# The second attention of a two-layer vision tower: keys, queries and values evicted as one block, context halves in one instruction, probability scaling and variance on GpSimd

**Profile.** How to read it: one execution, slowest core, us unless ns; L and a number is a source line. 1 busy time by engine, 2 the same in 40 slices (tenths; PEclk the granted TensorE clock), 3 DMA queues, 4 the chain that set the end, 5 groups by cost and what they waited for, 6 DMA issues and landing times. The chain is left out here.

```text
span 1230.8 us, 46564 instructions
## 1 busy us (share of the span) xinstructions
PE 1009.0 (82%) x16982; PEld 900.9 (73%) x16982; DVE 828.0 (67%) x2436; ACT 634.5 (52%) x1743; POOL 585.5 (48%) x780
## 2 busy tenths in 40 slices
PE   2899999985999898978943899899556899999960
PEld 1777777764999887977842788788445889999950
DVE  3788888864777565655623788888567777777643
ACT  2465666553324444444511777677430867777631
POOL 4788888860001465655652333333201456555552
PEclk9999999985999999999986555555555999999995
DMA  5011111104002344355332000000061555543235
GB/s 189 18 43 40 39 39 39 39 15 140 24 23 83 100 104 104 60 146 154 56 53 84 20 27 24 24 23 20 18 208 41 144 148 124 120 121 53 48 51 162
DMA packets 61298, 91.32 MB, mean 74 GB/s; under 512 B 9725, under 2 KB 46047, under 8 KB 60592
## 3 DMA queue, kind: packets, MB, share of 16 engines
q1 hardware_dynamic: 44288, 66.18, 16.9%
q0 software_dynamic: 16896, 23.60, 11.2%
HBM read 68.72 MB, written 23.92 MB: 75 GB/s over the span
## 5 line engine op out<-in xcount | busy, mean ns | idle before, releaser
L851 PE MATMUL m_bank<-m_xt_hl,m_w_hl 128*128 128x128 f16 x4080 | 260.6, 221 | 3.8 <-DVE m_xt_hl L1243 3.8
L851 PEld LDWEIGHTS m_bank<-m_xt_hl,m_w_hl 128*128 128x128 f16 x4080 | 246.0, 99 | 8.7 <-DVE m_xt_hl L1243 3.2
L861 PE MATMUL m_bank<-m_w_hl,m_hid_hl 128*128 128x256 f16 x1740 | 210.1, 275 | 3.6 <-DVE m_y L1236 1.5
L1037 POOL DMA_INDIRECT sum<-m_y,m_y_rows x86 | 142.2, 1653 | 95.6 <-DMA sum<-m_y,m_y_rows 84.2
L861 PEld LDWEIGHTS m_bank<-m_w_hl,m_hid_hl 128*128 128x128 f16 x1740 | 167.9, 99 | 23.2 <-DVE m_hid_hl L1218 1.9
L1023 POOL DMA_INDIRECT m_x<-x,m_idx x88 | 92.9, 1056 | 107.0 <-PE m_bank L842 84.2
L1218 DVE TENSOR_TENSOR m_hid_hl<-m_hidden,m_hid_hl 128x256 f16<-128x256 f32 x290 | 120.2, 424 | 23.2 <-ACT m_hid_hl L962 17.9
L956 ACT ACTIVATE m_hidden<-m_bank,m_b 128x128 f32<-128x128 f32 x328 | 100.1, 375 | 54.6 <-PE m_bank L851 49.2
L962 ACT ACTIVATE m_hid_hl<-m_hidden 128x256 f16<-128x256 f32 x208 | 86.4, 423 | 50.7 <-PE m_bank L861 45.3
L1243 DVE TENSOR_TENSOR m_xt_hl<-m_bank,m_xt_hl 128x256 f16<-128x256 f32 x87 | 36.8, 423 | 92.3 <-ACT m_xt_hl L944 92.1
L944 ACT ACTIVATE m_xt_hl<-m_bank 128x256 f16<-128x256 f32 x87 | 33.8, 389 | 114.9 <-PE m_bank L851 77.1
(11 more groups left out here) (267 smaller groups left out, 2305.5 us busy)
## 6 DMA issues: line engine op xcount, KB each, us to landing
plan_w_stage<-experts SPq DMA_DIRECT2D x56, 256.0 KB, 3.8
plan_w_stage<-experts SPq DMA_DIRECT2D x32, 384.0 KB, 3.5
a_x_in<-patches SPq DMA_DIRECT2D x32, 216.0 KB, 4.9
x<-a_h SPq DMA_DIRECT2D x128, 37.0 KB
m_rows_in<-x SPq DMA_DIRECT2D x6, 640.0 KB, 6.6
sum<-x SPq DMA_DIRECT2D x1, 2496.0 KB
sum<-m_rows_in SPq DMA_DIRECT2D x19, 128.0 KB
a_x<-sum SPq DMA_DIRECT2D x64, 37.0 KB
```

The source lines that it names most:

```text
L851: ins = nc.tensor.matmul(psH[k % NB][:, z, mm], up_w(b, a, z, c, 2 * k + mm), xt[:, r, c], start=i == 0, stop=i == 3 * DC - 1)
L861: ins = nc.tensor.matmul(psY, hid_hl[:, a, m], down_w(b, z, m), start=m == 0 and (a, z) == (0, 0), stop=m == HC - 1 and a == 1)
L1037: nc.gpsimd.indirect_dma_start(out=acc_rows, out_offset=bass.IndirectOffsetOnAxis(ap=y_rows[:, b:b + 1], axis=0), in_=y[:, b], in_offset=N ...
```

**Old kernel.**

| what | value |
|---|---|
| median of three runs | 1238.16 us |
| the profiled execution | 1232.56 us, span 1230.8 us |
| PE (matmul) busy over the span | 1009.0 us (82%) |
| DVE (VectorE) busy | 828.0 us (67%) |
| ACT (ScalarE) busy | 634.5 us (52%) |
| POOL (GpSimd) busy | 585.5 us (48%) |
| second attention, the residual sum of line 1744 | 32 times, first at 691.5 us, last at 884.3 us |

**Reference program.**

```python
def _L1_attn_ref(h_t, W_DQ, b_DQ, W_UQ, b_UQ, W_DKV, b_DKV, W_UK, b_UK, W_UV, b_UV, W_QR, b_QR, W_KR, b_KR, W_O, b_O):
    c_q = h_t @ W_DQ + b_DQ
    c_kv = h_t @ W_DKV + b_DKV
    q_c = (c_q @ W_UQ + b_UQ).reshape(b, s, N_HEADS, D_K).transpose(0, 2, 1, 3)
    k_c = (c_kv @ W_UK + b_UK).reshape(b, s, N_HEADS, D_K).transpose(0, 2, 1, 3)
    v_c = (c_kv @ W_UV + b_UV).reshape(b, s, N_HEADS, D_K).transpose(0, 2, 1, 3)
    q_r = (c_q @ W_QR + b_QR).reshape(b, s, N_HEADS, D_HR).transpose(0, 2, 1, 3)
    k_r = (h_t @ W_KR + b_KR)[:, None, :, :]
    ...
    q = jnp.concatenate([q_c, q_r], axis=-1)
    k = jnp.concatenate([k_c, k_r], axis=-1)
    attn = jax.nn.softmax(jnp.einsum('bhsd,bhtd->bhst', q, k) * scale, axis=-1)
    o = jnp.einsum('bhst,bhtd->bhsd', attn, v_c)
    return o.transpose(0, 2, 1, 3).reshape(b, s, N_HEADS * D_K) @ W_O + b_O
h = _layernorm(h + _L0_ffn_ref(...))
h = _layernorm(h + _L1_attn_ref(h, ...))
```

**Modification.** Queries, key parts and values come out of PSUM in one instruction each on ScalarE and VectorE (a 128 x 106 block `cat_hl`) where there were three. For this the latent weights are padded to 128 columns, the latent bias enters as a matmul of its own with a row of ones, the query matmul contracts over 128 rows where it had 33 (zero weights in the rest), and the score matmul over 97 where it had 65. The two halves of the mixed context lie in two neighbouring PSUM banks and are evicted by one instruction per engine; their bias is folded into the output bias ahead of the loop. The scaling of the probabilities by the reciprocal row sum moves from VectorE to GpSimd. Adding epsilon to the variances moves there as well, and the first and second norm of a step share one addition, one power and one shift instruction on two columns. The shift stands first in VectorE's step, where the two shifts stood behind the low parts of context and latents.

```diff
-    QK = DL + DR + 1
     CAT = 2 * DL + DR
+    QK = CAT + 1
...
-        var_eps = sb("var_eps", [128, 1])
-        rstd = sb("rstd", [128, 1])
-        shift = sb("shift", [128, 1])
...
+        var_eps = sb("var_eps", [128, 2])
+        rstd = sb("rstd", [128, 2, 2])
+        shift = sb("shift", [128, 2, 2])
...
         h2_bias = sb("h2_bias", [128, 4, D])
         ht_hl = sb("ht_hl", [128, 2, 2, DC, 128], F16)
-        k_hl = sb("k_hl", [QK, 4, 2, PAIR], F16)
-        c_hl = sb("c_hl", [TOP + DL + 1, 2, 2, PAIR], F16)
-        v_hl = sb("v_hl", [128, 4, 2, DL], F16)
...
+        psMX = ps("psMX", [128, 2, 512])
+        psM = psMX[:, 0]
+        psX = psMX[:, 1, 0:D].rearrange("p (c n) -> p c n", c=DC)
...
-        psM = ps("psM", [128, 512])
-
-        psA = [t[:, 0:DC * SEQ].rearrange("p (c q) -> p c q", c=DC) for t in (psM[:], psX[:].rearrange("p c n -> p (c n)"))]
+
+        psA = psMX[:, :, 0:DC * SEQ].rearrange("p i (c q) -> p i c q", c=DC)
...
+        def both(st, skew):
+
+            now = st.active(skew), st.active(skew + 6)
+            p, b, _, _ = st.item(skew if now[0] else skew + 6)
+            return any(now), slice(0 if now[0] else 1, 2 if now[1] else 1), b, p if now[0] else p + 6
...
-            sp.wait_ge(S("zeroed"), 5)
+            sp.wait_ge(S("x_zeroed"), 1)
...
-                products(psC.rearrange("p (i q) -> p i q", i=2), lambda a, c: w_cat_hl[:, a, c], by_image, DC)
+                nc.tensor.matmul(psC, b_cat_hl[:], ones[:], start=True, stop=False)
+                products(psC.rearrange("p (i q) -> p i q", i=2), lambda a, c: w_cat_hl[:, a, c], by_image, DC, first=False)
...
-                    ins = products(psQ[h // 4][:, :, h % 4], lambda a, c: m_hl[TOP:TOP + DL + 1, a, h],
-                                   lambda a, c: c_hl[TOP:TOP + DL + 1, b, a].rearrange("r (i q) -> r i q", i=2), 1)
+                    ins = products(psQ[h // 4][:, :, h % 4], lambda a, c: m_hl[:, a, h],
+                                   lambda a, c: cat_hl[:, b4, a, 0:PAIR].rearrange("r (i q) -> r i q", i=2), 1)
...
-                            ins = nc.tensor.matmul(psA[i][32 * j:32 * j + 32, c], v_hl[rows, b4, z], pt_hl[rows, a, h],
+                            ins = nc.tensor.matmul(psA[32 * j:32 * j + 32, i, c], cat_hl[rows, b4, z, PAIR:], pt_hl[rows, a, h],
...
-                    for i in range(2):
-                        act.wait_ge(S("mixed"), 2 * p + 1 + i)
-                        nc.scalar.activation(ctx_hl[:, 0, :, i, 0:SEQ], psA[i], ACT.Identity, bias=b_kv_ws[:, 0:1]).then_inc(S("ctx_high"), 1)
+                    act.wait_ge(S("mixed"), p + 1)
+                    nc.scalar.activation(ctx_hl[:, 0, :, :, 0:SEQ].rearrange("p c i q -> p i c q"), psA, ACT.Copy).then_inc(S("ctx_high"), 1)
...
-                    wait(act, S("q"), 2 * (p - 1))
-                    wait(act, S("mixed"), 2 * (p - 3))
-                    nc.scalar.activation(k_hl[0:TOP, b4, 0], psC[0:TOP], ACT.Identity, bias=b_cat_ws[0:TOP, 0:1])
-                    nc.scalar.activation(c_hl[TOP:CAT, b, 0], psC[TOP:CAT], ACT.Identity, bias=b_cat_ws[TOP:CAT, 0:1])
-                    nc.scalar.activation(v_hl[:, b4, 0], psV, ACT.Copy).then_inc(S("latent_high"), 1)
+                    wait(act, S("mixed"), p - 3)
+                    nc.scalar.activation(cat_hl[:, b4, 0], psCV[:], ACT.Copy).then_inc(S("latent_high"), 1)
...
-                    act.wait_ge(S("shift2"), p + 1)
+                    act.wait_ge(S("shift"), p + 7)
                     wait(act, S(f"h3_out{b}"), 32 * hp)
-                    nc.scalar.activation(h3[:, b], r[:], ACT.Identity, scale=rstd2[:, 0:1], bias=shift2[:, 0:1]).then_inc(S("h3"), 1)
+                    nc.scalar.activation(h3[:, b], r[:], ACT.Identity, scale=rstd[:, b, 1:2], bias=shift[:, b, 1:2]).then_inc(S("h3"), 1)
...
-            for t, v in ((p_hl, 0.0), (ctx_hl, 0.0), (x, 0.0), (half_power, -0.5), (q_wide, 0.0)):
-                nc.gpsimd.memset(t[:], v).then_inc(S("zeroed"), 1)
-            pool.wait_ge(S("zeroed"), 5)
+            nc.gpsimd.memset(x[:], 0.0).then_inc(S("x_zeroed"), 1)
+            for t in (m_hl, p_hl, ctx_hl, q_wide):
+                nc.gpsimd.memset(t[:], 0.0).then_inc(S("zeroed"), 1)
+            nc.gpsimd.memset(half_power[:], -0.5).then_inc(S("powers"), 1)
+            nc.gpsimd.memset(eps[:], EPS).then_inc(S("powers"), 1)
...
-                if st.active(7):
-                    p, b, _, _ = st.item(7)
-                    pool.wait_ge(S("var_eps2"), p + 1)
-                    wait(pool, S("h3"), p)
-                    nc.gpsimd.tensor_tensor(rstd2[:], var_eps2[:], half_power[:], ALU.pow).then_inc(S("rstd2"), 1)
-                if st.active(1):
-                    p, b, _, b4 = st.item(1)
-                    pool.wait_ge(S("var_eps"), p + 1)
-                    wait(pool, S("h2"), p)
-                    nc.gpsimd.tensor_tensor(rstd[:], var_eps[:], half_power[:], ALU.pow).then_inc(S("rstd"), 1)
+                if st.active(5):
+                    p, b, _, _ = st.item(5)
+                    flat = prob[:, b].rearrange("r t i k -> r (t i) k")
+                    pool.wait_ge(S("row_inv"), p + 1)
+                    nc.gpsimd.tensor_tensor(flat, flat, row_inv[:].unsqueeze(2).broadcast_to([TRIO, 6, SEQ]), ALU.mult).then_inc(S("prob"), 1)
+                some, which, b, n = both(st, 1)
+                if some:
+                    if st.active(7):
+                        p, _, _, _ = st.item(7)
+                        wait(pool, S("h3"), p - 1)
+                        pool.wait_ge(S("moments2"), p + 1)
+                    if st.active(1):
+                        p, _, _, _ = st.item(1)
+                        wait(pool, S("h2"), p - 1)
+                        pool.wait_ge(S("moments"), p + 1)
+                    nc.gpsimd.tensor_tensor(var_eps[:, which], moments[:, b, which, 1], eps[:, which], ALU.add).then_inc(S("var_eps"), 1)
+                    pool.wait_ge(S("var_eps"), n + 1)
+                    nc.gpsimd.tensor_tensor(rstd[:, b, which], var_eps[:, which], half_power[:, which], ALU.pow).then_inc(S("rstd"), 1)
...
             def step(st):
+                some, which, b, n = both(st, 2)
+                if some:
+                    dve.wait_ge(S("rstd"), n + 1)
+                    nc.vector.scalar_tensor_tensor(shift[:, b, which], moments[:, b, which, 0], -1.0, rstd[:, b, which], ALU.mult, ALU.mult).then_inc(S("shift"), 1)
                 if st.active(7):
                     p, b, _, _ = st.item(7)
-                    for i in range(2):
-                        dve.wait_ge(S("ctx_high"), 2 * p + 1 + i)
-                        nc.vector.scalar_tensor_tensor(ctx_hl[:, 1, :, i, 0:SEQ], psA[i], b_kv_ws[:, 0:1], ctx_hl[:, 0, :, i, 0:SEQ],
-                                                       ALU.add, ALU.subtract).then_inc(S("ctx_low"), 1)
+                    dve.wait_ge(S("ctx_high"), p + 1)
+                    nc.vector.tensor_tensor(ctx_hl[:, 1, :, :, 0:SEQ].rearrange("p c i q -> p i c q"), psA,
+                                            ctx_hl[:, 0, :, :, 0:SEQ].rearrange("p c i q -> p i c q"), ALU.subtract).then_inc(S("ctx_low"), 1)
                 if st.active(4):
                     p, b, _, b4 = st.item(4)
                     dve.wait_ge(S("latent_high"), p + 1)
-                    nc.vector.scalar_tensor_tensor(k_hl[0:TOP, b4, 1], psC[0:TOP], b_cat_ws[0:TOP, 0:1], k_hl[0:TOP, b4, 0], ALU.add, ALU.subtract)
-                    nc.vector.scalar_tensor_tensor(c_hl[TOP:CAT, b, 1], psC[TOP:CAT], b_cat_ws[TOP:CAT, 0:1], c_hl[TOP:CAT, b, 0], ALU.add, ALU.subtract)
-                    nc.vector.tensor_tensor(v_hl[:, b4, 1], psV, v_hl[:, b4, 0], ALU.subtract).then_inc(S("latent_low"), 1)
-                if st.active(2):
-                    p, _, _, _ = st.item(2)
-                    dve.wait_ge(S("rstd"), p + 1)
-                    wait(dve, S("h2"), p)
-                    nc.vector.scalar_tensor_tensor(shift[:], moments[:, 0:1], -1.0, rstd[:], ALU.mult, ALU.mult).then_inc(S("shift"), 1)
-                if st.active(8):
-                    p, _, _, _ = st.item(8)
-                    dve.wait_ge(S("rstd2"), p + 1)
-                    wait(dve, S("h3"), p)
-                    nc.vector.scalar_tensor_tensor(shift2[:], moments2[:, 0:1], -1.0, rstd2[:], ALU.mult, ALU.mult).then_inc(S("shift2"), 1)
+                    nc.vector.tensor_tensor(cat_hl[:, b4, 1], psCV[:], cat_hl[:, b4, 0], ALU.subtract).then_inc(S("latent_low"), 1)
...
                 if st.active(7):
                     p, _, _, _ = st.item(7)
                     dve.wait_ge(S("r"), p + 1)
                     nc.vector.bn_stats(stats2[:], r[:]).then_inc(S("stats2"), 1)
+                if st.active(1):
+                    p, b, _, b4 = st.item(1)
+                    dve.wait_ge(S(f"x_in{b4}"), 32 * (st.h + (1 if st.u >= 1 else 0)))
+                    nc.vector.bn_stats(stats[:, b], x[:, b4]).then_inc(S("stats"), 1)
                 if st.active(5):
```

(102 more changed lines are left out.)

40 lines of the change are left out of this document (19 added, 21 removed).

**Effect.** Change in run time: +0.85%.

The changed kernel takes 1248.1 us (median of four runs, 1245.73 to 1251.23) against 1238.01 us before (1232.51 to 1238.18): a ratio of 1.0085, with a 95% interval of 1.0058 to 1.0111. It is slower by about 10 us, outside the range of 1213 to 1238 us. Its profiled execution took 1245.73 us, with a span of 1244.0 us.

A forecast was written before the change was run, and what follows sets the result against it. VectorE's order bounded the 6.40 us step; VectorE alone would fall to about 5 us, but TensorE and the ring through GpSimd hold it at 6.0. 0.4 us less over some 31 steps gives 12 us: 1226 us, between 1213 and 1238.

The forecast's parts named there:

- VectorE's order sets the old period, not TensorE: Second attention loop: VectorE's fixed order sets the 6.40 us period, idle only 0.87 us; TensorE is close behind at 6.0 us.
- 0.4 us less in each of 31 periods: Second attention loop: the period falls to 6.0 us, 0.4 less, over some 31 steps, 12 us in all.
- VectorE loses some 1.3 us of work a step: VectorE, each step: loses scaling 0.364 us, latent low parts about 0.5, second context half 0.2, small norm instructions 0.3.
- GpSimd's chain of scaling, addition and power: GpSimd, behind the reciprocal and before the shift: scaling 0.6 to 0.7 us, addition 0.2 to 0.55, power 0.55.
- The ring from the shift over VectorE to the reciprocal, and through GpSimd back to the shift: Each step: about 4 us on VectorE from shift to reciprocal, then GpSimd's scaling, addition and power; 5.6 to 6.0 us.
- The way named for ending slower: Loop: GpSimd's addition costs as much as its power and waits stay whole; ring 6.7 us, 1248 us; slower had chance 0.14.
- the waits for ScalarE and the projection: VectorE's waits in a step; staying whole was a condition for ending slower; those for ScalarE were 0.40 and 0.47 us.
- TensorE at half clock keeps 6.0 us a step and gets one more bias matmul: TensorE at clock 0.50: 6.0 us busy a step, plus one bias matmul, named as holding the gain back.
- set-up and earlier first load: Ahead of the loop: the larger set-up and the earlier first load were taken to come out about even.

**Why the prediction was wrong.**

The forecast was 1226 us, the measurement 1248.1 us. The main cause: VectorE's shift instruction, which reads two tensors from SBUF, now runs beside two GpSimd instructions (the low part of the probabilities and the residual's bias addition) and is held up until both are done. It takes 1.22 us where each of the two old shift instructions took 0.15. As the change put it first in VectorE's step, the low part of the context, the output projection on TensorE and the residual sum all wait behind it. The loop's mean period rose from 6.22 to 6.68 us. A lower clock is not the cause: from 700 to 860 us the granted clock rose from 0.52 to 0.69. With GpSimd kept quiet while the shift runs, and nothing else changed, the kernel took 1219.68 us against 1239.31 us before; with the shift rewritten to read one tensor and a scalar of the row, in the same place and beside the same GpSimd work, it took 1218.25 us against 1233.68 us.

Point by point:

- **VectorE's order sets the old period, not TensorE.** Right. A step at a granted clock of 0.77 took 6.40 us, and the one ahead of it at 0.50 took 6.46. But the forecast of 0.4 us less in each of 31 periods took all of them as 6.40 us, while their mean was 6.22.
- **VectorE loses some 1.3 us of work a step.** About right: VectorE is busy 5.34 us in a step of the kernel before and 4.32 us with GpSimd kept quiet, 1.0 us less. One context instruction of 0.30 us and one latent instruction of 0.25 us stand where two of about 0.28 and three of 0.28, 0.29 and 0.19 us stood, and the scaling of 0.364 us is gone.
- **GpSimd's chain of scaling, addition and power takes 1.35 to 1.8 us.** Right: 0.557 + 0.195 + 0.707 = 1.46 us.
- **The ring from the shift over VectorE to the reciprocal, and through GpSimd back to the shift, is 5.6 to 6.0 us.** This is the step that failed. It priced the shift as in the old trace, 0.15 us. The old trace had that price because the two GpSimd instructions ended 0.4 us before the shift began. The change took away the work that had stood in between, since the shift now starts as soon as the power is done, and GpSimd starts its next two instructions at the same moment. At a granted clock of 1.00 a step takes 5.20 us with GpSimd kept quiet and 6.25 us in the changed kernel, and the 1.05 us between them are the shift's. At 0.50 the changed kernel needs 6.97 to 7.37 us in the middle of the loop, since VectorE then also waits for the late output projection. (The terms as they were given, 4 us and 1.35 to 1.8, add up to 5.35 to 5.8 us and not to 5.6 to 6.0.)
- **The way named for ending slower, at 1248 us, was a slow addition on GpSimd with the waits for ScalarE and the projection left whole.** The time was hit by luck and the reason wrong: the addition takes 0.195 us.
- **TensorE at half clock keeps 6.0 us a step and gets one more bias matmul.** Incomplete. The 24 query matmuls of a step, with weights of 97 columns where there were 65, take 2.19 us at half clock, where they took 1.73, and TensorE is busy 6.3 to 6.5 us in a step at 0.50. (The score matmuls contract over 128 rows in the trace, not over 97 as said of the change, and take 0.73 us as before.) This did not make the outcome, since the kernel with GpSimd kept quiet and the one with the rewritten shift have these matmuls too. But a step at half clock could hardly have come down to 6.0 us.

With the collision gone the change gains some 15 to 20 us, where 12 had been forecast. That this is near is luck, as it does not come from where it was forecast. In the trace with GpSimd kept quiet the stage, from its first transfer to the last residual sum, takes 13.9 us less than before:

- 5.3 us are gained ahead of the first residual sum, where the forecast had put set-up and earlier first load at about even. The first load starts 1.4 us behind the stage's first transfer, where it started 5.9 us behind.
- 6.2 us are gained in the first seven periods, which take 5.49 us on average, where they took 6.37.
- Only 2.3 us are gained in the next eighteen, from a mean of 6.47 to 6.34 us and not to 6.0. There VectorE waits for the loads of the input, which come every 6.37 us.

The loss needed both the collision and the place. With the shift put back behind the low parts of context and latents it still took a median of 1.10 us, but the kernel took 1224.08 us, as TensorE's wait before the output projections fell from 27.2 to 2.1 us in the same 160 us. And a collision alone is dear enough: in the kernel before, with GpSimd's low part only delayed until it met the shifts, the first shift of a step rose from a median of 0.15 to 0.67 us and the time from 1239.31 to 1252.68 us.

The Trainium skill, page "SBUF — State Buffer", section "SBUF: two separate sides", says that VectorE and GpSimd share a pair of ports as an exclusive lock, that a VectorE instruction with two SBUF inputs needs it against a GpSimd instruction that reads SBUF, and that the later one is blocked for the whole of the other. The shift agrees with this: 0.54 us behind one GpSimd instruction, 1.22 us behind two in a row, 0.16 us behind none, and two instructions with one tensor input in 0.33 us beside both. One overlap does not agree: in the kernel before, VectorE's scaling, with two inputs from SBUF, took its 0.36 us beside GpSimd's power, which reads SBUF as well.

Two things stay open. That the transfers hold the middle of the loop once the collision is gone is read from the trace with GpSimd kept quiet; no run changed them, and in the other variants VectorE's waits are spread over the power on GpSimd, the projection on TensorE, ScalarE and the loads. And which part of the change (one block, one context instruction, scaling, variance) brings how much of the gain was not tried.

**What to carry to other kernels.**

Before moving work to GpSimd or moving a VectorE instruction in its order, list the VectorE instructions that read two tensors from SBUF and look in the timeline at what GpSimd does at their new time: a duration read from the old trace holds only for the old neighbours. Look there too for the one step in which the instruction takes far longer than its median; here the old trace had one, 0.71 us beside a median of 0.15. And ask of a shorter period whether the loads and stores can keep up with it. Keep a small instruction with such a form away from the head of an engine's step, or write it with one tensor and a scalar of the row; here that one line moved the ratio to the kernel before from 1.0085 to 0.9869. When a tiny instruction in a trace lasts many times its usual time, compare its end with the ends of the other engines' instructions before blaming its shape.

**What the runs showed of the hardware that was not expected.**

- A VectorE instruction that is held up by one GpSimd instruction does not get its turn between that and the next one: when GpSimd went on without a pause, the shift waited for both, 0.61 and 0.73 us long, and ended within 0.02 us of the second.
- Not every overlap costs. In the kernel before, the scaling on VectorE, which also reads two tensors from SBUF, ran in 0.36 us while GpSimd's power on one column was under way (842.11 to 842.47 us beside 841.88 to 842.43, though recorded spans on GpSimd are rough); the low parts that read one operand from PSUM kept their 0.28 us beside GpSimd's low part and bias addition (785.18 to 786.14 us beside 784.91 to 786.18).
- The issue of a transfer took longer when SyncE did not pause. In the kernel before, where SyncE waits for each second norm, two stores of 37 KB take it 0.6 to 0.7 us and two loads 0.8 to 2.0 us; with GpSimd kept quiet, where it issues without a break, 2.6 and 3.0 to 3.3 us.
